# A pairwise-product tower: padded lookup tables and reordered first loads, transposing events of two groups, gathers released by units of products

## The chip, the cores and the metric

The kernel runs on one core of a Trainium2 chip. Its time is the device time of one execution in microseconds. Before the change three executions took 450.87, 451.19 and 454.69 us, a median of 451.19.

## The reference

There are 1024 samples with 32 fields each. A field's id picks a row of 64 floats from its table. For each of the 496 pairs of fields (first, second) one number comes out: the embedding of the first is multiplied by a 64x64 matrix of that pair, and the result is summed against the embedding of the second.

```python
e = stack([tbl_0[ids[:, 0]], ..., tbl_31[ids[:, 31]]], axis=1)      # 1024 x 32 x 64
p, q = e[:, ROW], e[:, COL]                                         # the 496 pairs
kp = einsum('bpj,ipj->bpi', p, kernel)                              # a 64x64 matrix per pair
z = sum(kp * q, axis=-1)                                            # 1024 x 496
h = concatenate([z, dense_ctx], axis=1)                             # + 16 columns = 512
h = maximum(h @ W_top1 + b_top1, 0); h = maximum(h @ W_top2 + b_top2, 0); y = h @ W_top3
```

All is float32. Tables have 1000, 1250, 12500 or 125000 rows.

## The kernel before

**Stages and units.** The batch is cut into four stages of 256 samples (`WIDTH`). Two fields form a group: 128 partitions hold the two 64-float embeddings, transposed, of 256 samples (`pair`). A stage has 62 units of products, 248 in all (`u`). A unit is four matmuls (function `products`, L535): two take the lower 64 partitions and two the upper, so that two run side by side in the array, and each writes 128 x 256 of a PSUM tile `kp`. Every float32 matmul of a product shows as two records, so a unit is x8 in the trace. VectorE multiplies each unit's `kp` by a pair of other embeddings and puts the product in `prod` (L481; at the six mixed units of a stage two smaller instructions, L491). There are three `kp` tiles: the products of unit u wait for VectorE to be done with unit u-3. After five or six units TensorE sums the products over the partitions (function `reductions`, L552, x40 or x48 in the trace), which makes columns of z.

**Transposing events.** A group reaches `pair` by an event (function `transpose_event`). GpSimd gathers four blocks of rows by an indirect DMA (L375: two blocks of 128 samples times two fields) into a ring of buffers `raw`; TensorE transposes the group in two instructions into the one PSUM tile `tr_ps` (L519); ScalarE copies it to `pair` (L393). The next event waits for that copy. The list `TRANSPOSE_AT` says before which unit each event stands in TensorE's program. There are 16 groups a stage and 64 events. With `RAW_RING` = 4, a gather starts when the event that used its buffer four groups earlier is done.

**Lookups.** In the first stage groups 0, 2 and 4 (`LOOKUP`) are not gathered: their six fields have tables of 1000 rows. Each table is loaded whole onto 125 partitions with 8 rows each (L338). VectorE compares the ids, which a broadcast load puts on all these partitions (L332), with the row numbers (`row_sb`, L341), and so makes one-hot matrices in the space of `prod` (L464, 16 instructions a group). TensorE multiplies tables by one-hots and has the transposed rows at once (L511, x32 in the trace).

**The start.** Each queue issues in program order. SyncE's: ids and row numbers of lookup 0, tables 0, ids 1, tables 1, first block of the products' matrices `k_sb` (`load_k(0)`, L321, 512 KB), ids 2, tables 2, blocks 1 and 2. ScalarE's: all ids for the gathers, the identity, the summing matrix `ones_sel`, and the dense columns (512 KB) that are added to z at a stage's end. TensorE's program starts with lookup 0, the event of group 1, lookup 1, unit 0, the event of group 3, unit 1, lookup 2, unit 2, the event of group 5, and unit 3. From unit 3 on comes the regular flow of units, events and sums. It ends with three dense layers (L573, L579, L586).

Of the kernel before, what the change touches and what calls it, by code (L numbers as in the profile page):

```python
# [27 lines left out]
RAW_RING = 4  # L28
# [3 lines left out]
STAGES = (1, 1, 1, 1)  # L32
# [167 lines left out]
def group_event(st, k):  # L200
# [31 lines left out]
def pairwise_tower(nc, dense, ids, hot_ids, row_no, tables, kd, ident_in, sel_in, w1, b1, w2, b2, w3, out):  # L232
    from contextlib import ExitStack
    ctx = ExitStack()
    with ctx:
# [13 lines left out]
        hot_ids_sb = sb("hot_ids_sb", [P, len(LOOKUP), 2, WIDTH], I32)  # L249
# [421 lines left out]
```

## Time and profile before

| | |
|---|---|
| profiled execution | 451.39 us, of which the span is 449.6 us |
| TensorE, matmul busy | 95% of the span |
| VectorE, ScalarE, GpSimd busy | 67%, 16%, 51% |
| chain that ended last: TensorE | 94% |
| granted TensorE clock, mean | 0.996 of full |

The span runs from the first to the last instruction. The chain that ended last is followed back from the last instruction; a share in it is time that the end hangs on. A matmul's record lasts longer than the engine is taken by it, since matmuls overlap; so the time of a run of matmuls is read as the difference between its start and the next run's start, as the chain gives it.

### The profile page before, as it was taken

What the parts mean: (1) busy time and instruction counts of PE and PEld (TensorE: products, weight loads), DVE (VectorE), ACT (ScalarE), POOL (GpSimd) and SP (SyncE); (2) the same over time, 40 slices, a digit from 0 to 9 for tenths busy, and PEclk for the clock granted to TensorE, in tenths of its full rate; (3) what the DMA queues carried; (4) which work ended last, traced back from release to release, by engine and by line L of the source; (5) the groups of instructions that cost most, each with busy time, mean ns of one, the idle gap of its engine ahead of it and who ended that gap; (6) DMA issues with size and microseconds to landing.
All of it is one profiled execution on the core that took longest, in us unless ns stands there. A gap on an engine that the chain in (4) does not pass through costs nothing.

```text
span 449.6 us, 10096 instructions
## 1 busy us (share of the span) xinstructions
PE 428.5 (95%) x4290; PEld 282.2 (63%) x4290; DVE 303.2 (67%) x324; ACT 70.6 (16%) x154; POOL 231.2 (51%) x248
## 2 busy tenths in 40 slices
PE   0769999999999999999999999999999999999997
PEld 0447666766676666767676676767676766664442
DVE  4466687786878686886888787877887787860000
ACT  1002211102021111011221110111210201101122
POOL 4775776556576656565767574747674300000000
PEclk9989999999999999999999999999999999999999
DMA  5663444342111111110111110111151000000000
GB/s 138 201 190 81 126 123 125 99 131 63 22 40 39 25 32 25 22 41 18 39 36 29 30 28 19 39 23 36 30 178 33 14 1 14 2 1 1 0 0 0
DMA packets 15316, 23.55 MB, mean 52 GB/s; under 512 B 5505, under 2 KB 7809, under 8 KB 15144
## 3 DMA queue, kind: packets, MB, share of 16 engines
q1 hardware_dynamic: 6884, 14.14, 10.4%
q0 software_dynamic: 7808, 8.01, 8.4%
q10 hardware_dynamic: 580, 0.76, 0.6%
q8 instruction: 34, 0.56, 0.5%
q14 instruction: 10, 0.08, 0.1%
HBM read 20.79 MB, written 0.00 MB: 46 GB/s over the span
## 4 chain that ended last, share of the span: by engine, by line
PE 94%; DMA 4%; issue 1%; SPq 1%; ACT 0%
PE kp L535 52%; PE z_ps L552 25%; PE kp L573 6%; PE tr_ps L519 5%; DMA k_sb<-in_tbl 4%; PE kp L579 3%; PE tr_ps L511 2%; PE kp L586 0%; SPq L338 0%; SPq L332 0%; ACT prod L437 0%; ACT pair L393 0%; SPq L341 0%
## 5 line engine op out<-in xcount | busy, mean ns | idle before, releaser
L481 DVE TENSOR_TENSOR prod<-kp,pair 128x1024 f32<-128x1024 f32 x224 | 259.1, 1217 | 83.7 <-PE kp L535 83.7
L375 POOL DMA_INDIRECT raw<-in_tbl,ids_sb x244 | 231.0, 947 | 121.6 <-issue 67.0
L535 PE MATMUL kp<-pair,k_sb 64*128 64x256 f32 x1984 | 238.8, 386 | 0.0
L535 PEld LDWEIGHTS kp<-pair,k_sb 64*128 64x128 f32 x1984 | 182.6, 186 | 42.1 <-DVE prod L481 11.3
L552 PE MATMUL z_ps<-prod,ones_sel 128*32 128x256 f32 x1984 | 117.0, 381 | 0.0
L552 PEld LDWEIGHTS z_ps<-prod,ones_sel 128*32 128x32 f32 x1984 | 59.5, 110 | 50.7 <-issue 10.7
L393 ACT ACTIVATE pair<-tr_ps 128x256 f32<-128x256 f32 x64 | 24.7, 385 | 247.5 <-PE tr_ps L519 218.5
L511 PE MATMUL tr_ps<-prod,k_sb 125*64 125x256 f32 x96 | 14.7, 473 | 17.7 <-DMA k_sb<-in_tbl 13.6
L491 DVE TENSOR_TENSOR prod<-kp,pair 128x512 f32<-128x512 f32 x48 | 30.0, 681 | 0.0
L573 PE MATMUL kp<-z_sb,k_sb 128*128 128x512 f32 x64 | 28.0, 596 | 0.0
L519 PEld LDWEIGHTS tr_ps<-ident,raw 128*128 128x128 f32 x122 | 12.3, 141 | 24.3 <-issue 23.3
L519 PE MATMUL tr_ps<-ident,raw 128*128 128x128 f32 x122 | 26.7, 301 | 0.5 <-DMA k_sb<-in_tbl 0.5
L464 DVE TENSOR_SCALAR prod<-hot_ids_sb,row_sb 125x256 f32<-125x256 int32 x48 | 15.1, 389 | 15.0 <-DMA hot_ids_sb<-in_hot_ids 8.5
L511 PEld LDWEIGHTS tr_ps<-prod,k_sb 125*64 125x64 f32 x96 | 9.3, 172 | 22.4 <-issue 18.9
L573 PEld LDWEIGHTS kp<-z_sb,k_sb 128*128 128x128 f32 x64 | 12.0, 190 | 15.2 <-issue 15.2
L405 ACT ACTIVATE pair<-pair 64x512 f32<-64x512 f32 x32 | 20.1, 628 | 0.8
L411 ACT ACTIVATE z_sb<-z_ps 128x256 f32<-128x256 f32 x12 | 4.6, 384 | 69.3 <-PE z_ps L552 69.3
L404 ACT ACTIVATE pair<-pair 64x256 f32<-64x256 f32 x32 | 13.1, 408 | 7.1 <-DVE prod L491 6.7
L579 PE MATMUL kp<-prod,k_sb 128*128 128x512 f32 x32 | 13.9, 592 | 0.0
L431 ACT ACTIVATE prod<-kp,b_sb 128x512 f32<-128x512 f32 x8 | 5.5, 687 | 37.5 <-PE kp L573 19.3
L579 PEld LDWEIGHTS kp<-prod,k_sb 128*128 128x128 f32 x32 | 6.1, 190 | 7.7 <-issue 7.7
L448 DVE TENSOR_TENSOR z_sb<-z_ps,z_sb 128x256 f32<-128x256 f32 x4 | 1.7, 417 | 5.5 <-PE z_ps L552 5.5
(9 smaller groups left out, 7.4 us busy)
## 6 DMA issues: line engine op xcount, KB each, us to landing
k_sb<-in_kd SPq DMA_DIRECT2D x15, 512.0 KB, 4.1
raw<-in_tbl,ids_sb POOLq DMA_INDIRECT x244
pair<-pair SPq DMA_DIRECT2D x32, 64.0 KB, 2.2
k_sb<-in_tbl SPq DMA_DIRECT2D x6, 250.0 KB
k_sb<-in_w SPq DMA_DIRECT2D x1, 1024.0 KB
hot_ids_sb<-in_hot_ids SPq DMA_DIRECT2D x3, 250.0 KB
z_sb<-in_dense ACTq DMA_DIRECT2D x1, 512.0 KB, 8.5
k_sb<-in_w SPq DMA_DIRECT2D x1, 512.0 KB
```

Source lines behind the costliest of these rows:

```text
L375: nc.gpsimd.indirect_dma_start(raw[:, r % RAW_RING, i, n, :], None, tables[f], bass.IndirectOffsetOnAxis(ap=ids_sb[:, 2 * b + i, f:f + 1], ...
L393: nc.scalar.activation(pair[:, group_place(st, k):group_place(st, k) + n, :], tr_ps[:, 0:n * WIDTH].rearrange("p (n w) -> p n w", n=n), AC ...
L405: nc.scalar.activation(pair[both, a:b + 1:b - a, :], pair[both, k + 1:k + 2, :].broadcast_to([64, 2, WIDTH]), ACT.Copy).then_inc(mixed_cop ...
L464: nc.vector.tensor_scalar(hot(i, n, c), hot_ids_sb[0:SMALL_P, i, n, :], row_sb[0:SMALL_P, c:c + 1], None, ALU.is_equal).then_inc(hot_ready, 1)
L481: nc.vector.tensor_tensor(prod[:, u % PROD_RING, :, :].rearrange("p q (i n) -> p (q i) n", i=UNIT_SLOTS), kp[u % KP_RING][:, :, :].rearran ...
L491: last = nc.vector.tensor_tensor(prod[:, u % PROD_RING, :, i * WIDTH:(i + 1) * WIDTH], kp[u % KP_RING][:, :, i * WIDTH:(i + 1) * WIDTH], p ...
L511: last = nc.tensor.matmul(tr_ps[64 * i:64 * i + 64, 0:WIDTH], table_sb[0:SMALL_P, lookup, i, c, :], hot(lookup, i, c), start=(c == 0), sto ...
L519: last = nc.tensor.transpose(tr_ps[:, to:to + P], raw[:, r % RAW_RING, i, :, :].rearrange("p a n -> p (a n)"), ident[:, :])
L535: last = nc.tensor.matmul(kp[u % KP_RING][:, q, i * WIDTH:(i + 1) * WIDTH], k_sb[rows, x, :], pair[rows, group_place(st, owner // 2), :], ...
L552: last = nc.tensor.matmul(z_ps[32 * g:32 * g + 32, :], ones_sel[:, 30 - col:62 - col], prod[:, u % PROD_RING, q, i * WIDTH:(i + 1) * WIDTH ...
L573: last = nc.tensor.matmul(dst[:, 0, :], w1_sb[:, c, n * P:(n + 1) * P], z_sb[:, c, h * ROWS:(h + 1) * ROWS], start=(c == 0), stop=(c == FC ...
L579: last = nc.tensor.matmul(dst[:, 0, :], w2_sb[:, c, n * P:(n + 1) * P], h1_sb[:, h, c, :], start=(c == 0), stop=(c == N1 - 1))
```

## The change

Four things are done. **One:** the six lookup tables come padded to 1024 rows in an array `small`, laid out with the partition first, and each lookup's two tables are one DMA onto 128 partitions. Ids and row numbers go to 128 partitions too. VectorE's comparison takes both fields in one instruction of 512 columns, 8 a lookup in the place of 16 of 256. **Two:** ScalarE's queue loads first the ids of stage 0 alone (32 KB of the 128 KB), then the identity and the summing matrix, then the rest of the ids; the dense columns go to SyncE's queue at unit 24. **Three:** from the second stage on an event transposes two groups (four transposes, one copy of 512 columns), at new places; `RAW_RING` is 6. **Four:** from the second stage on each group's gathers also wait until a number of units of products is done (`GATHER_AT`).

```diff
-RAW_RING = 4
+RAW_RING = 6
-STAGES = (1, 1, 1, 1)
+STAGES = (1, 2, 2, 2)
-SMALL_P, SMALL_C = 125, 8
+SMALL, SMALL_C = 1000, 8
+DENSE_AT = 24
-TRANSPOSE_AT = [0, 0, 0, 1, 2, 3, 7, 9, 13, 15, 20, 23, 25, 31, 36, 41, 43, 47, 52, 57, 61, 62, 66, 71, 74, 77, 82,
...
+TRANSPOSE_AT = [0, 0, 0, 1, 2, 3, 7, 9, 13, 16, 20, 23, 28, 31, 36, 41, 43, 52, 57, 66, 71, 82, 87, 98, 103, 114,
...
+GATHER_AT = [0, 0, 0, 0, 0, 0, 0, 0, 0, 0, 0, 0, 0, 29, 33, 38, 42, 43, 47, 52, 56, 57, 61, 68, 72, 73, 77, 84,
...
-                sp.dma_start(hot_ids_sb[0:SMALL_P, i, :, :],
-                             hot_ids[i:i + 1, :, :].broadcast_to([SMALL_P, 2, WIDTH])).then_inc(hot_ids_in[i], 16)
+                sp.dma_start(hot_ids_sb[:, i, :],
+                             hot_ids[i:i + 1, :].broadcast_to([P, 2 * WIDTH])).then_inc(hot_ids_in[i], 16)
             def load_tables(i):
-                for n in range(2):
-                    table = tables[2 * LOOKUP[i] + n].rearrange("(p c) e -> p c e", c=SMALL_C)
-                    sp.dma_start(table_sb[0:SMALL_P, i, n, :, :], table).then_inc(table_in[i], 16)
+                sp.dma_start(table_sb[:, i, :, :, :], small[:, i, :, :, :]).then_inc(table_in[i], 16)
...
+                if u == DENSE_AT:
+                    sp.wait_ge(kp_done, u + 1)
+                    sp.dma_start(z_sb[:, FC - 1, :], dense).then_inc(dense_in, 16)
...
             for r, (g, b) in enumerate(GATHER):
+                if b and not GATHER[r - 1][1]:
+                    pool.wait_ge(ids_rest_in, 16)
                 if r >= RAW_RING and EVENT_OF[r - RAW_RING] != (EVENT_OF[r - RAW_RING - 1] if r > RAW_RING else None):
                     pool.wait_ge(transposed, EVENT_OF[r - RAW_RING] + 1)
+                if GATHER_AT[r]:
+                    pool.wait_ge(kp_done, GATHER_AT[r])
...
-            act.dma_start(ids_sb[:, :, :], ids).then_inc(ids_in, 16)
+            act.dma_start(ids_sb[:, 0:WIDTH // P, :], ids[:, 0:WIDTH // P, :]).then_inc(ids_in, 16)
             act.dma_start(ident[:, :], ident_in).then_inc(consts_in, 16)
             act.dma_start(ones_sel[:, :], sel_in).then_inc(consts_in, 16)
-            act.dma_start(z_sb[:, FC - 1, :], dense).then_inc(dense_in, 16)
+            act.dma_start(ids_sb[:, WIDTH // P:, :], ids[:, WIDTH // P:, :]).then_inc(ids_rest_in, 16)
...
                 for c in range(SMALL_C):
-                    for n in range(2):
-                        nc.vector.tensor_scalar(hot(i, n, c), hot_ids_sb[0:SMALL_P, i, n, :],
-                                                row_sb[0:SMALL_P, c:c + 1], None,
-                                                ALU.is_equal).then_inc(hot_ready, 1)
+                    nc.vector.tensor_scalar(hot(i, c), hot_ids_sb[:, i, :], row_sb[:, c:c + 1], None,
+                                            ALU.is_equal).then_inc(hot_ready, 1)
```

TensorE's program from before unit 36 to unit 64, before (L535 is a product, x20 is five units; L519 transposes, L552 sums):

```order
L519 MATMUL tr_ps<-ident,raw 128x128 x2
L535 MATMUL kp<-pair,k_sb 128x256 x20
L552 MATMUL z_ps<-prod,ones_sel 32x256 x20
L519 MATMUL tr_ps<-ident,raw 128x128 x2
L535 MATMUL kp<-pair,k_sb 128x256 x8
L519 MATMUL tr_ps<-ident,raw 128x128 x2
L535 MATMUL kp<-pair,k_sb 128x256 x16
L552 MATMUL z_ps<-prod,ones_sel 32x256 x24
L519 MATMUL tr_ps<-ident,raw 128x128 x2
L535 MATMUL kp<-pair,k_sb 128x256 x20
L552 MATMUL z_ps<-prod,ones_sel 32x256 x20
```

And now (L531 transposes, L547 is a product, L564 sums):

```order
L531 MATMUL tr_ps<-ident,raw 128x128 x2
L547 MATMUL kp<-pair,k_sb 128x256 x8
L531 MATMUL tr_ps<-ident,raw 128x128 x4
L547 MATMUL kp<-pair,k_sb 128x256 x16
L564 MATMUL z_ps<-prod,ones_sel 32x256 x24
L547 MATMUL kp<-pair,k_sb 128x256 x20
L564 MATMUL z_ps<-prod,ones_sel 32x256 x20
L531 MATMUL tr_ps<-ident,raw 128x128 x4
L547 MATMUL kp<-pair,k_sb 128x256 x20
L564 MATMUL z_ps<-prod,ones_sel 32x256 x20
```

The event of two transposes before the sixth unit after it is gone, and one of four stands where one of two stood. Events now stand behind sums in nearly all places, and runs of five and six units are no longer cut.

SyncE's queue at the start, before (x2 are a lookup's two tables, `in_kd` the blocks of the products' matrices):

```order
L332 DMA hot_ids_sb<-in_hot_ids 125x512
L341 DMA row_sb<-in_row_no 125x8
L338 DMA k_sb<-in_tbl 125x512 x2
L332 DMA hot_ids_sb<-in_hot_ids 125x512
L338 DMA k_sb<-in_tbl 125x512 x2
L321 DMA k_sb<-in_kd 128x1024
L332 DMA hot_ids_sb<-in_hot_ids 125x512
L338 DMA k_sb<-in_tbl 125x512 x2
```

And now:

```order
L341 DMA hot_ids_sb<-in_hot_ids 128x512
L348 DMA row_sb<-in_row_no 128x8
L345 DMA k_sb<-in_small 128x1024
L341 DMA hot_ids_sb<-in_hot_ids 128x512
L345 DMA k_sb<-in_small 128x1024
L330 DMA k_sb<-in_kd 128x1024
L341 DMA hot_ids_sb<-in_hot_ids 128x512
L345 DMA k_sb<-in_small 128x1024
```

The order of this queue is the same up to unit 24; what differs is 128 partitions for 125 and one DMA for two.

## Rows read from the trace of the kernel before

**Rows 1.** The page's first and fourth part: busy time, and the chain that ended last.

```profile
PE 428.5 (95%) x4290; PEld 282.2 (63%) x4290; DVE 303.2 (67%) x324; ACT 70.6 (16%) x154; POOL 231.2 (51%) x248
...
PE 94%; DMA 4%; issue 1%; SPq 1%; ACT 0%
```

**Rows 2.** Timeline of the start: start us, us, engine, line, what, count [idle before <-releaser].

```profile
0.74 0.39 SPq L332 DMA_DIRECT2D hot_ids_sb<-in_hot_ids  x1
1.53 0.72 SPq L338 DMA_DIRECT2D k_sb<-in_tbl  x2
5.13 1.08 POOL L375 DMA_INDIRECT raw<-in_tbl,ids_sb  x1 [4.69 <-DMA ids_sb<-in_ids]
6.54 5.06 DVE L464 TENSOR_SCALAR prod<-hot_ids_sb,row_sb 125x256 f32<-125x256 int32 x16 [6.54 <-DMA row_sb<-in_row_no]
7.77 0.95 POOL L375 DMA_INDIRECT raw<-in_tbl,ids_sb  x1 [0.30 <-issue]
9.03 0.95 POOL L375 DMA_INDIRECT raw<-in_tbl,ids_sb  x1 [0.31 <-issue]
13.59 5.64 PE L511 MATMUL tr_ps<-prod,k_sb 125*64 125x256 f32 x32 [13.59 <-DMA k_sb<-in_tbl]
20.62 3.67 PE L511 MATMUL tr_ps<-prod,k_sb 125*64 125x256 f32 x32 [0.47 <-ACT pair L393]
30.46 5.36 PE L511 MATMUL tr_ps<-prod,k_sb 125*64 125x256 f32 x32 [3.67 <-issue]
37.19 3.08 PE L535 MATMUL kp<-pair,k_sb 64*128 64x256 f32 x26
```

**Rows 3.** Stretches of the start: us, busy of PE, PEld, DVE, ACT, POOL (count), PEclk, DMA share, GB/s.

```profile
14.00:16.00 2.00, 2.00 (x12) 1.30 (x10) 0.34 (x2) 0.00 (x0) 1.67 (x2) 1.00 0.44 145
16.00:18.00 2.00, 2.00 (x14) 1.22 (x13) 2.00 (x8) 0.00 (x0) 1.39 (x3) 1.00 0.38 138
22.00:24.00 2.00, 2.00 (x22) 1.26 (x18) 0.00 (x0) 0.00 (x0) 1.43 (x2) 1.00 0.98 249
32.00:34.00 2.00, 2.00 (x13) 1.36 (x11) 0.36 (x1) 0.00 (x0) 1.43 (x2) 0.50 0.43 143
```

**Rows 4.** The page's sixth part: DMA issues, count, KB each, median us from issue to landing.

```profile
k_sb<-in_kd SPq DMA_DIRECT2D x15, 512.0 KB, 4.1
...
pair<-pair SPq DMA_DIRECT2D x32, 64.0 KB, 2.2
...
k_sb<-in_kd SPq DMA_DIRECT2D x1, 256.0 KB, 3.1
```

**Rows 5.** The chain that ended last, in order of time: start us, us, what.

```profile
69.69 0.37 PE tr_ps L519 x2
70.06 5.86 PE kp L535 x48
75.92 2.73 PE z_ps L552 x48
...
178.99 4.73 PE kp L535 x40
183.71 2.30 PE z_ps L552 x40
...
186.38 1.93 PE kp L535 x16
188.31 0.37 PE tr_ps L519 x2
188.68 3.65 PE kp L535 x32
...
258.58 2.79 PE kp L535 x24
...
307.11 1.06 PE kp L535 x8
```

**Rows 6.** Groups of instructions by line in the regular flow (37.18 to 401.84 us): busy, mean ns | idle before.

```profile
L481 DVE TENSOR_TENSOR prod<-kp,pair 128x1024 f32<-128x1024 f32 x222 | 256.7, 1217 | 83.7 <-PE kp L535 83.7
```

**Rows 7.** Timeline of one transpose, its window closed before the second and opened after it.

```profile
371.39 0.33 PE L519 MATMUL tr_ps<-ident,raw 128*128 128x128 f32 x1
...
371.56 0.27 PE L519 MATMUL tr_ps<-ident,raw 128*128 128x128 f32 x1
```

**Rows 8.** The waits: engine, line waited for: us in total, times, longest us.

```profile
POOL raw L375 <- issue: 67.0, 219, 0.5
POOL raw L375 <- PE tr_ps L519: 49.8, 24, 2.8
```

**Rows 9.** Line L321, the loads of blocks: from issue to landing.

```profile
DMA to landing us min/median/max: 3.1/4.0/15.3
```

More of the change, by code:

```diff
@@ L201, in group_event @@
     return next(e for e, (s, first, n, raws) in enumerate(EVENT) if s == st and first <= k < first + n)
-TRANSPOSE_AT = [0, 0, 0, 1, 2, 3, 7, 9, 13, 15, 20, 23, 25, 31, 36, 41, 43, 47, 52, 57, 61, 62, 66, 71, 74, 77, 82,
-                87, 90, 93, 98, 103, 105, 109, 114, 119, 123, 124, 128, 133, 136, 139, 144, 149, 152, 155, 160, 165,
-                167, 171, 176, 181, 185, 186, 190, 195, 198, 201, 206, 211, 214, 217, 222, 227]
+TRANSPOSE_AT = [0, 0, 0, 1, 2, 3, 7, 9, 13, 16, 20, 23, 28, 31, 36, 41, 43, 52, 57, 66, 71, 82, 87, 98, 103, 114,
+                119, 128, 133, 144, 149, 160, 165, 176, 181, 190, 195, 206, 211, 222]
 assert len(TRANSPOSE_AT) == len(EVENT)
@@ L210 @@
            for u in range(UNITS) for s in unit_slots(u) for tile in SLOT[s] for g in groups_of(tile))
+GATHER_AT = [0, 0, 0, 0, 0, 0, 0, 0, 0, 0, 0, 0, 0, 29, 33, 38, 42, 43, 47, 52, 56, 57, 61, 68, 72, 73, 77, 84,
+             88, 89, 93, 100, 104, 105, 109, 114, 118, 119, 123, 130, 134, 135, 139, 146, 150, 151, 155, 162,
+             166, 167, 171, 176, 180, 181, 185, 192, 196, 197, 201, 208, 212]
+assert len(GATHER_AT) == len(GATHER)
+assert all(GATHER_AT[r] <= TRANSPOSE_AT[EVENT_OF[r]] for r in range(len(GATHER)))
 def events_at(u):
@@ L229, in dense_row, with pairwise_tower @@
     return 32 * (n // (32 - used)) + used + n % (32 - used)
-def pairwise_tower(nc, dense, ids, hot_ids, row_no, tables, kd, ident_in, sel_in, w1, b1, w2, b2, w3, out):
+def pairwise_tower(nc, dense, ids, hot_ids, row_no, small, tables, kd, ident_in, sel_in, w1, b1, w2, b2, w3, out):
     from contextlib import ExitStack
@@ L248, in pairwise_tower @@
         w3_sb = sb("w3_sb", [P, N2, 32])
-        hot_ids_sb = sb("hot_ids_sb", [P, len(LOOKUP), 2, WIDTH], I32)
+        hot_ids_sb = sb("hot_ids_sb", [P, len(LOOKUP), 2 * WIDTH], I32)
         row_sb = sb("row_sb", [P, SMALL_C])
@@ L260, in pairwise_tower, with hot @@
             "p (i n c e) -> p i n c e", i=len(LOOKUP), n=2, c=SMALL_C)
-        def hot(i, n, c):
-            at = (SMALL_C * n + c) * WIDTH
-            return prod[0:SMALL_P, HOT_UNITS * i + at // (2 * ROWS), at // ROWS % 2, at % ROWS:at % ROWS + WIDTH]
+        def hot(i, c):
+            return prod[:, HOT_UNITS * i + c // 2, c % 2, :]
         W_SLOTS = (FC * HID1 + N1 * HID2) // P
@@ L281, in pairwise_tower @@
         ids_in = sem("ids_in")
+        ids_rest_in = sem("ids_rest_in")
         consts_in = sem("consts_in")
@@ L506, in transpose_event @@
                 if lookup is not None:
-                    pe.wait_ge(table_in[lookup], 2 * 16)
+                    pe.wait_ge(table_in[lookup], 16)
                     for c in range(SMALL_C):
+                        pe.wait_ge(hot_ready, SMALL_C * lookup + c + 1)
                         for i in range(2):
-                            pe.wait_ge(hot_ready, 2 * (SMALL_C * lookup + c) + i + 1)
-                            last = nc.tensor.matmul(tr_ps[64 * i:64 * i + 64, 0:WIDTH],
-                                                    table_sb[0:SMALL_P, lookup, i, c, :], hot(lookup, i, c),
+                            last = nc.tensor.matmul(tr_ps[64 * i:64 * i + 64, 0:WIDTH], table_sb[:, lookup, i, c, :],
+                                                    hot(lookup, c)[:, i * WIDTH:(i + 1) * WIDTH],
                                                     start=(c == 0), stop=(c == SMALL_C - 1), skip_group_check=True)
@@ L616 @@
     tables = [tables[f] for f in field_at]
+    small = _np.zeros((2 * len(LOOKUP), P * SMALL_C, EMBED), _np.float32)
+    for i in range(len(LOOKUP)):
+        for n in range(2):
+            small[2 * i + n, 0:SMALL] = tables[2 * LOOKUP[i] + n]
+    small = small.reshape(len(LOOKUP), 2, P, SMALL_C, EMBED).transpose(2, 0, 1, 3, 4)
     pair_no = {}
@@ L649 @@
     ids = ids_in.reshape(BLOCKS, P, FIELDS).transpose(1, 0, 2)
-    hot_ids = _np.stack([ids_in[0:WIDTH, 2 * k:2 * k + 2].transpose(1, 0) for k in LOOKUP])
-    row_no = _np.arange(SMALL, dtype=_np.float32).reshape(SMALL_P, SMALL_C)
+    hot_ids = _np.stack([ids_in[0:WIDTH, 2 * k:2 * k + 2].transpose(1, 0).reshape(-1) for k in LOOKUP])
+    row_no = _np.arange(P * SMALL_C, dtype=_np.float32).reshape(P, SMALL_C)
     sel = _np.zeros((P, 64), _np.float32)
@@ L654 @@
     sel[64:128, 31] = 1.0
-    arrays = {"dense": dense_rows, "ids": ids, "hot_ids": hot_ids, "row_no": row_no, "ident": _np.eye(P, dtype=_np.float32), "sel": sel}
+    arrays = {"dense": dense_rows, "ids": ids, "hot_ids": hot_ids, "row_no": row_no, "small": small, "ident": _np.eye(P, dtype=_np.float32), "sel": sel}
     for f in range(FIELDS):
@@ L666 @@
     out = nc.dram_tensor("out_y", (HALVES, ROWS), _mybir.dt.float32, kind="ExternalOutput").ap()
-    pairwise_tower(nc, ap["dense"], ap["ids"], ap["hot_ids"], ap["row_no"], [ap[f"tbl_{f}"] for f in range(FIELDS)], ap["kd"],
+    pairwise_tower(nc, ap["dense"], ap["ids"], ap["hot_ids"], ap["row_no"], ap["small"], [ap[f"tbl_{f}"] for f in range(FIELDS)], ap["kd"],
                    ap["ident"], ap["sel"], ap["w1"], ap["b1"], ap["w2"], ap["b2"], ap["w3"], out)
```

3 lines of the change are left out of this document (1 added, 2 removed).

## The prediction

> **What bounds the kernel now.** I read the page's busy shares and its chain first: TensorE is busy for 95% of the span and holds 94% of the chain [rows 1]. So the end hangs on TensorE's program, and only two things can move it: time in which TensorE waits, and time that its own instructions take. VectorE and GpSimd count only where TensorE waits for them. The timeline of the start [rows 2] shows the waits: nothing runs on it before 13.59, when the first lookup's tables land; lookup 2 starts at 30.46 after 3.67 idle; unit 3, from which all is regular, starts at 37.19. I call that moment T3. Then the chain in order of time [rows 5] gives every run's own length, since its pieces are differences between starts.
>
> The median of the runs is 451.19; the profiled execution took 451.39, its span 449.6, so 1.8 lie around the span. The sum is made on the span, and 1.8 added.
>
> **Part one, the first loads.** The stretches [rows 3] tell why the tables are late. From 14 to 18 us, with ids and tables in SyncE's queue and gathers beside them, the share of the 16 DMA engines is 0.44 and 0.38 at 145 and 138 GB/s; from 22 to 24, in the 512 KB blocks of 128 partitions, it is 0.98 at 249. At 32 to 34 it is 0.43 again. So some six or seven of 16 engines work on a queue of 125-partition transfers and the gathers. The two DMAs of tables 0, 500 KB, are issued at 1.53 and landed at 13.59, 12 us, where a block of 512 KB in the regular flow lands in 4.1 [rows 2, 4].
>
> The Trainium skill ("DMA: Bandwidth & Descriptors", on why a DMA increments its semaphore by 16) says that a DMA from SyncE is spread over the largest number up to 16 that divides its slowest dimension, so 125 partitions get 5 engines and 128 all 16. By that rule the share of a queue of such transfers would be 0.31, and the trace's 0.38 with gathers beside it agrees.
>
> The price of a load on 128 partitions comes from [rows 4]: 512 KB land in 4.1 us, 256 KB in 3.1, so 2.1 fixed and 1.0 for every 256 KB. Ids 0 are issued at 0.74 [rows 2]: they land at 0.74 + 3.1 = 3.8. Tables 0 follow with 512 KB: 5.8. ScalarE's queue carries 224 KB beside it, at most 0.9 more: 6.7. I take 6.2. At the same rate the whole queue up to tables 2 (three times 256 KB of ids and 512 KB of tables and one block, 11 us of transfer) has landed by 0.74 + 2.1 + 11 + 0.9 = 15, ahead of its use below.
>
> VectorE starts comparing when ids and row numbers are in, at 4.3 instead of 6.54. Sixteen comparisons of 256 columns take 5.06 [rows 2], 0.32 each; eight of 512 columns lie between 8 x 0.32 = 2.6 (nothing grows with columns) and 5.06 (all does). I take 4.7, nearest the upper end. One-hots of the three lookups are then complete at 9.0, 13.7 and 18.4.
>
> TensorE starts lookup 0 at 6.2. The first lookup took 5.64 against 3.67 for the second, although the stretches at 14 to 18 show the granted clock at 1.00 [rows 2, 3]: its first records come at twice the distance. I leave this warm start as it is. It takes 0.7 for each of VectorE's eight comparisons, which come every 0.59, so it does not wait for them. From the start of lookup 0 to T3 before: 37.19 - 13.59 = 23.6. Of this, 3.67 were the idle time ahead of lookup 2 and 5.36 - 3.67 = 1.69 its slow pace after it, at a granted clock of 0.50, which is 1.2 GHz of 2.4 [rows 3]. Both go if nothing keeps TensorE waiting: 18.2 remain. T3 = 6.2 + 18.2 = **24.4**. Lookup 1 then starts at 6.2 + 7.0 = 13.2 and lookup 2 at about 19.4; its one-hots are ready at 18.4 and its tables at 15. Saving: 37.2 - 24.4 = **12.8**. Ends of the range: tables at 5.2 and everything else hidden gives T3 = 23.4; tables at 8.5 gives 26.7.
>
> **What is late next: the gathers.** GpSimd issues one gather every 1.25 us [rows 2], 5.0 a group, 13 groups for the first stage, and this pace does not change. It starts when the ids of stage 0 are in: 5.13 before, about 3.5 now for a quarter of the bytes. Its n-th group's last gather is issued at 3.5 + 5.0n - 1.25, and lands some 2.2 later, as a copy of 64 KB does [rows 4]. Group 8 is the sixth (groups 0, 2 and 4 are lookups): landed at 34.5. TensorE wants it behind unit 12, which by the runs of [rows 5] is T3 + 3.65 + 0.37 + 1.93 + 2.30 + 0.37 + 3.65 = T3 + 12.3 = 36.7. So this fits with 2.2 us to spare, and groups 6, 7 and 9 by the same working with 3 or more. Were T3 below 22.2, the gathers would be the bound.
>
> **Part two, dense columns.** 512 KB leave ScalarE's queue at the start (2 us of transfer at the rate above) and stand in SyncE's at unit 24, where the queue waits for unit 24's products anyway, ahead of a block of `k_sb` that is used 12 units later. Behind them in that queue stand that block and the copy for mixed fields of unit 25, which is wanted 20 units on. Costs nothing; without this cover, 2 us once.
>
> **Part three, events of two groups.** All of this is on TensorE's own path. By the program's order, behind unit 40 there were runs of 1, 2, 3, 4, 5 and 6 units 3, 3, 12, 9, 25 and 1 times, and 49 events. Now they are 0, 1, 0, 4, 28 and 9 times, one event of two transposes and 24 of four. Sums are unchanged. Run lengths are 1.06, 1.93, 2.79, 3.65, 4.73 and 5.86 [rows 5]. The first four rise by 0.86 a unit; the fifth and the sixth carry 0.2 and 0.5 more, which is the wait for VectorE (1217 ns a unit [rows 6], three tiles). So an event in the middle of six units was nearly free: 2.79 + 0.37 + 2.79 = 5.95 against 5.86. Behind a sum it costs its whole 0.37. Runs: 199.4 before, 201.7 now, **+2.3**. Events: 49 x 0.37 = 18.1 before. An event of four costs 0.37 and two more transposes. The second starts 0.17 after the first [rows 7], the upper bound, in which the first's uncovered weight load lies. The lower bound is the stream: 256 columns of a product take 0.86 / 4 = 0.216, so 128 take 0.108. I take 0.11, since later weight loads are covered as in the products: 0.59 an event, 14.5 in all, **-3.6**. Together -1.3; with 0.17 it is +1.6.
> The copy of 512 columns has three units at least before its first use, against one or none in stage 0. Between units 3 and 40 nine events stay, two of them cut other runs: -0.3. Mixed units inside longer runs make VectorE slower there: +0.2.
>
> **Part four, gathers released by units.** GpSimd waited now and then already (49.8 us for an event [rows 8]). Now a pair's second group is released ten units before its event. From unit 42 to the event at 52 TensorE's program takes 0.86 + 0.59 + 3.65 + 2.73 + 4.73 + 2.30 = 14.9, four gathers and their landing 5.0 + 2.2. So 7 us are spare. Queued behind the wait on GpSimd are only gathers of later groups, with later events. Nothing gained, nothing lost.
>
> **Sum:** -12.8 - 1.3 - 0.3 + 0.2 = -14.2. 449.6 - 14.2 + 1.8 = 437.2.
>
> **The Trainium skill** (the same page, "Anatomy of one DMA") gives 2.0 us and 436 GB/s for a transfer: by it ids and tables 0 would have landed at 0.74 + 2.0 + 1.8 = 4.5, the first lookup could start at the pace of VectorE's comparisons, at about 5, and the sum would be 1 us lower. No stretch of this trace moves more than 249 GB/s under a full share, so the rows' rate stands.
>
> **Rivals.**
> - *The bytes, not the partitions, were slow* (8%). For it: the rate at 14 to 18 us was only 140 GB/s. At that rate tables 0 (1.0 MB with all before and beside them) land at 9.2 and tables 2 at 24; lookup 2 waits, runs at the low clock as before, and T3 is 31: saving 6. Time 444. Against it: 249 GB/s a few us later in the same queue.
> - *The gathers become the bound* (12%). Before, with the engines full of loads at the start, a 512 KB block took up to 15.3 us to land against a median of 4.0 [rows 9]. If the sixth group lands 4.5 us later than 2.2 after its last issue, TensorE waits 2.3 us in stage 0. Time 439.5. Against it: the loads should be over by 17 us, the group's gathers come at 29 to 33.
> - *The new waits on GpSimd hold up the events* (2%, the other side: slower). The place is the transposing event, which waits for both groups. The second group's last gather starts 3.75 after its release, so an event stalls from 11.1 us (14.9 - 3.75) between last issue and landing; at 11.9 each of the 24 events stalls 0.8, which gives 456. Against it: a copy of 64 KB lands in 2.2 [rows 4].
> - *The change does less than it says* (2%): the table DMA is late for a reason of its own, such as the chip's first transfers. Time 450.
> The forecast has 76%, and 437.2 is its time.
>
> **Range:** 434.8 (T3 at 22.2, where the gathers would bound it, saves 2.2 more) to 442 (T3 at 26.7 adds 2.3 and a transpose of 0.17 adds 2.9; it takes in the gathers' case); that leaves out most of the 444 case and the last two. About 1% can be told from no change here: faster by over 1% 0.95, within 0.03, slower 0.02.
>
> **What would show it.** Right: lookup 0 starts at 5.5 to 7, no idle time ahead of lookup 2 and no granted clock under 1.00 there; unit 3 at 24 to 25; comparisons of 0.59; events of four at 0.59 in the chain, runs of six at 5.9; TensorE waiting for no gather. Wrong: an event piece longer than 0.7 or a gap ahead of L531, a DMA share of 0.4 in the first 10 us, idle stretches with the clock at 0.50.

## The result and the profile after

The changed kernel takes 444.39 us (median of ten executions, 442.79 to 445.31) against 451.5 for the kernel before beside it: a ratio of 0.9829, 95% interval 0.9801 to 0.9857. It is faster, by 7.1 us (under 2%) where 14 were forecast, and 2.4 us above the upper end of the range. The profiled execution took 443.84, its span 442.0; as before, 1.8 lie around the span.

The page's first and fourth part, changed kernel. They answer to [rows 1]: TensorE's share of the end has grown from 94% to 95%, and GpSimd's 1% is new in the chain.

```profile
PE 427.7 (97%) x4290; PEld 281.2 (64%) x4290; DVE 298.1 (67%) x300; ACT 66.9 (15%) x130; POOL 236.1 (53%) x248
...
PE 95%; DMA 3%; POOL 1%; issue 0%; DVE 0%; ACT 0%; DVEq 0%
```

Timeline of the start, changed kernel, with the columns of [rows 2]. L523 are the lookups, L531 transposes, L547 products, L389 gathers, L477 comparisons.

```profile
1.66 0.42 SPq L345 DMA_DIRECT2D k_sb<-in_small  x1
5.54 9.69 DVE L477 TENSOR_SCALAR prod<-hot_ids_sb,row_sb 128x512 f32<-128x512 int32 x24 [5.54 <-DMA row_sb<-in_row_no]
5.61 1.08 POOL L389 DMA_INDIRECT raw<-in_tbl,ids_sb  x1 [5.16 <-DMA ids_sb<-in_ids]
7.04 5.96 PE L523 MATMUL tr_ps<-prod,k_sb 128*64 128x256 f32 x32 [7.04 <-DMA ones_sel<-in_sel]
8.52 1.28 POOL L389 DMA_INDIRECT raw<-in_tbl,ids_sb  x1 [0.30 <-issue]
10.11 5.24 POOL L389 DMA_INDIRECT raw<-in_tbl,ids_sb  x1 [0.30 <-issue]
16.88 0.66 PE L531 MATMUL tr_ps<-ident,raw 128*128 128x128 f32 x2 [3.88 <-DMA raw<-in_tbl,ids_sb]
18.01 5.60 PE L523 MATMUL tr_ps<-prod,k_sb 128*64 128x256 f32 x32 [0.47 <-ACT pair L407]
26.04 3.67 PE L523 MATMUL tr_ps<-prod,k_sb 128*64 128x256 f32 x32
31.08 3.72 PE L547 MATMUL kp<-pair,k_sb 64*128 64x256 f32 x32
```

Lookup 0 starts at 7.04 where it started at 13.59, so the tables do come early. Then TensorE stands 3.88 us and waits for group 1's gathers, the fourth of which took GpSimd 5.24 us in the place of 0.95; and the second lookup, right after the wait, takes 5.60 in the place of 3.67. Unit 3, the T3 of the prediction, starts at 31.08, not at 24.4.

Stretches of the start, changed kernel, with the columns of [rows 3]:

```profile
8.00:10.00 2.00, 2.00 (x12) 1.14 (x10) 2.00 (x6) 0.00 (x0) 1.50 (x2) 1.00 1.01 409
12.00:14.00 2.00, 1.00 (x10) 0.39 (x6) 2.00 (x7) 0.38 (x1) 2.00 (x1) 1.00 1.03 394
14.00:16.00 2.00, 0.00 (x0) 0.00 (x0) 1.23 (x4) 0.00 (x0) 1.70 (x2) 0.78 0.22 85
14.50:14.75 0.25, 0.00 (x0) 0.00 (x0) 0.25 (x1) 0.00 (x0) 0.25 (x1) 1.00 0.33 131
14.75:15.00 0.25, 0.00 (x0) 0.00 (x0) 0.25 (x2) 0.00 (x0) 0.25 (x1) 1.00 0.01 0
15.00:16.00 1.00, 0.00 (x0) 0.00 (x0) 0.23 (x1) 0.00 (x0) 0.70 (x2) 0.56 0.00 0
18.00:20.00 2.00, 1.99 (x10) 1.23 (x12) 0.00 (x0) 0.00 (x0) 1.54 (x2) 0.50 0.14 31
```

The last two numbers of a row are the answer to [rows 3]: the 16 DMA engines are full, at 409 GB/s where 0.44 and 145 stood, until the loads are over at 14.75. From then until 16 they move nothing. The granted clock falls to 0.50, which is 1.2 GHz, after TensorE has stood idle, and lookup 1 starts at it.

The regular flow in order of time, changed kernel, to be read beside [rows 5]:

```profile
101.04 2.29 PE z_ps L564 x40
103.33 0.59 PE tr_ps L531 x4
103.92 4.73 PE kp L547 x40
...
155.94 0.59 PE tr_ps L531 x4
156.52 5.86 PE kp L547 x48
```

An event of four transposes takes 0.59, runs of five and six units 4.73 and 5.86, as forecast. From unit 3 to the first dense layer the flow takes 363.13 us, and took 364.65 before (unit 3 at 37.19, the layer at 401.84): 1.5 less, where 1.4 were forecast. So in the profile the whole error sits ahead of unit 3.

### The profile page after: what moved, and what is told of

The parts are those of the page before. It is cut to its first block, busy times and chain, and to the rows that moved or that the text cites. A ratio compares the mean times of both kernels' runs of the same rounds, so it can differ in the third digit from the quotient of the medians.

```text
span 442.0 us, 10049 instructions
## 1 busy us (share of the span) xinstructions
PE 427.7 (97%) x4290; PEld 281.2 (64%) x4290; DVE 298.1 (67%) x300; ACT 66.9 (15%) x130; POOL 236.1 (53%) x248
## 3 DMA queue, kind: packets, MB, share of 16 engines
q1 hardware_dynamic: 6736, 14.72, 10.7%
## 4 chain that ended last, share of the span: by engine, by line
PE 95%; DMA 3%; POOL 1%; issue 0%; DVE 0%; ACT 0%; DVEq 0%
PE kp L547 53%; PE z_ps L564 26%; PE kp L585 6%; PE tr_ps L531 4%; PE kp L591 3%; PE tr_ps L523 2%; DMA raw<-in_tbl,ids_sb 2%; DMA ids_sb<-in_ids 1%; POOL raw L389 1%; PE kp L598 0%; DVE prod L493 0%; ACT prod L451 0%; ACT pair L407 0%; DVEq L492 0%
## 5 line engine op out<-in xcount | busy, mean ns | idle before, releaser
L389 POOL DMA_INDIRECT raw<-in_tbl,ids_sb x244 | 235.9, 967 | 110.7 <-issue 66.9
L547 PE MATMUL kp<-pair,k_sb 64*128 64x256 f32 x1984 | 240.2, 387 | 0.1
L547 PEld LDWEIGHTS kp<-pair,k_sb 64*128 64x128 f32 x1984 | 181.9, 186 | 50.1 <-DVE prod L493 21.5
L564 PE MATMUL z_ps<-prod,ones_sel 128*32 128x256 f32 x1984 | 117.0, 381 | 0.0
L564 PEld LDWEIGHTS z_ps<-prod,ones_sel 128*32 128x32 f32 x1984 | 59.6, 110 | 50.7 <-issue 13.7
L407 ACT ACTIVATE pair<-tr_ps 128x512 f32<-128x512 f32 (+1 forms) x40 | 20.5, 513 | 147.7 <-PE tr_ps L531 128.5
L531 PE MATMUL tr_ps<-ident,raw 128*128 128x128 f32 x122 | 21.7, 292 | 3.9 <-DMA raw<-in_tbl,ids_sb 3.9
L531 PEld LDWEIGHTS tr_ps<-ident,raw 128*128 128x128 f32 x122 | 12.8, 142 | 18.5 <-issue 18.5
L523 PE MATMUL tr_ps<-prod,k_sb 128*64 128x256 f32 x96 | 15.2, 487 | 7.5 <-DMA ones_sel<-in_sel 7.0
L585 PEld LDWEIGHTS kp<-z_sb,k_sb 128*128 128x128 f32 x64 | 12.0, 190 | 15.2 <-issue 15.2
L523 PEld LDWEIGHTS tr_ps<-prod,k_sb 128*64 128x64 f32 x96 | 8.5, 178 | 13.6 <-DMA ones_sel<-in_sel 7.0
L477 DVE TENSOR_SCALAR prod<-hot_ids_sb,row_sb 128x512 f32<-128x512 int32 x24 | 9.7, 479 | 5.5 <-DMA row_sb<-in_row_no 5.5
```

The costliest lines, as they stand in the source:

```text
L389: nc.gpsimd.indirect_dma_start(raw[:, r % RAW_RING, i, n, :], None, tables[f], bass.IndirectOffsetOnAxis(ap=ids_sb[:, 2 * b + i, f:f + 1], ...
L407: nc.scalar.activation(pair[:, group_place(st, k):group_place(st, k) + n, :], tr_ps[:, 0:n * WIDTH].rearrange("p (n w) -> p n w", n=n), AC ...
L523: last = nc.tensor.matmul(tr_ps[64 * i:64 * i + 64, 0:WIDTH], table_sb[:, lookup, i, c, :], hot(lookup, c)[:, i * WIDTH:(i + 1) * WIDTH], ...
L531: last = nc.tensor.transpose(tr_ps[:, to:to + P], raw[:, r % RAW_RING, i, :, :].rearrange("p a n -> p (a n)"), ident[:, :])
L547: last = nc.tensor.matmul(kp[u % KP_RING][:, q, i * WIDTH:(i + 1) * WIDTH], k_sb[rows, x, :], pair[rows, group_place(st, owner // 2), :], ...
L564: last = nc.tensor.matmul(z_ps[32 * g:32 * g + 32, :], ones_sel[:, 30 - col:62 - col], prod[:, u % PROD_RING, q, i * WIDTH:(i + 1) * WIDTH ...
```

## The experiments

Two theories were set against each other. **A:** SyncE's loads now fill the 16 DMA engines, and the gathers land only when the loads are over (in its first form: GpSimd cannot even hand over its fourth gather before that). **B:** VectorE's comparisons, now in 512 columns and back to back until 15.2, keep GpSimd from handing over its gathers. The first shows in the DMA share above.

The second shows in that the long gather ends at 15.35, 0.12 us after the last comparison (5.54 + 9.69 = 15.23), but 0.6 us after the last byte of the loads. The three other profiles with a long gather agree: it ends at 15.35 (`loads_only`), 15.40 (`no_gate`) and 15.37 (`fill`), each time 0.12 or 0.13 after the last comparison, with the loads over by 15.0 at the latest. So the long instruction ends with the comparisons and not with the loads, and A's first form is out. What the loads have to do with it, and with the landing, is the question for the runs.

The Trainium skill ("SBUF — State Buffer", on SBUF's two separate sides) states a rule for B: GpSimd cannot write descriptors while a VectorE instruction holds the port that the two share.

### Fewer loads early: `k_late`

```diff
             load_tables(2)
+            sp.wait_ge(raw_in[0], 4 * 16)
             for j in range(1, K_AHEAD):
                 load_k(j)
```

> The changed kernel, with blocks 1 and 2 of k_sb issued only when group 1's gathers have landed. Theory A (the 16 DMA engines are full with SyncE's loads, so GpSimd's fourth gather cannot be handed over until they drain): the loads end at about 12.9 us instead of 15.35, the fourth gather's instruction ends by about 13 instead of 15.3, TensorE's wait for group 1 shrinks from 3.9 to 1 to 1.5 us, the clock falls less or not at all; unit 3 starts at 27 to 29 instead of 31.1, time 440.5 to 442.5. Theory B (VectorE's comparisons, back to back until 15.2 us, keep GpSimd from writing descriptors): nothing changes, the fourth gather still ends at 15.3, time 444.4.

Measured: 441.84 us (440.0 to 445.2), ratio 0.981 (0.9755 to 0.9865). Timeline of `k_late` (L390 gathers, L532 transposes, L524 lookups, L548 products):

```profile
7.08 1.22 POOL L390 DMA_INDIRECT raw<-in_tbl,ids_sb  x1 [0.30 <-issue]
10.19 1.28 POOL L390 DMA_INDIRECT raw<-in_tbl,ids_sb  x1 [0.30 <-issue]
13.22 0.44 PE L532 MATMUL tr_ps<-ident,raw 128*128 128x128 f32 x2 [0.49 <-ACT pair L408]
14.13 3.67 PE L524 MATMUL tr_ps<-prod,k_sb 128*64 128x256 f32 x32 [0.47 <-ACT pair L408]
25.37 2.86 PE L548 MATMUL kp<-pair,k_sb 64*128 64x256 f32 x24
...
35.47 0.41 PE L532 MATMUL tr_ps<-ident,raw 128*128 128x128 f32 x2 [1.78 <-DMA raw<-in_tbl,ids_sb]
```

With 1 MB less in the queue group 1 is in time, neither lookup 1 nor lookup 2 is slow, and unit 3 starts at 25.37, though the comparisons ran back to back until 15.3 as before and the fourth gather took 1.28. So in this profile theory B alone, by which nothing should have changed, falls. The trace is that of the shortest of the four runs, however. Two runs took 440.0 and 440.4 us at a mean granted clock of 1.0, the other two 443.3 and 445.2 at 0.996 and 0.992. In those two TensorE ran at the low clock somewhere, and no trace shows where: holding back 1 MB does not remove the loss every time. And gathers beside the comparisons still take 1.28, and GpSimd is behind: at 33.7 TensorE waits 1.8 us for group 7, the next bound.

### More loads late: `all_late`

```diff
             load_k(0)
+            sp.wait_ge(raw_in[0], 4 * 16)
             load_hot_ids(2)
```

> The changed kernel, with ids 2, tables 2 and blocks 1 and 2 of k_sb issued only when group 1's gathers have landed. Theory A: the engines are free from about 10.5 us, the fourth gather ends by 11.3 and has landed by 13, TensorE does not wait for it and keeps its full clock in lookup 1 (3.7 us instead of 5.6); tables 2 land by 18, before lookup 2 at 20; unit 3 starts at 25.0 and the time is 438.3. Theory B gives the same, since the comparisons pause at 12.0 too. If neither holds, the gather is slow for a cause of its own: 444 or more.

Measured: 443.5 us (442.6 to 444.4), ratio 0.9828 (0.9797 to 0.9859): 5 us off, a miss. The timeline of `all_late` shows why.

```profile
12.84 0.33 SPq L341 DMA_DIRECT2D hot_ids_sb<-in_hot_ids  x1
14.47 3.67 PE L524 MATMUL tr_ps<-prod,k_sb 128*64 128x256 f32 x32 [0.47 <-ACT pair L408]
21.60 0.41 PE L532 MATMUL tr_ps<-ident,raw 128*128 128x128 f32 x2 [2.39 <-DMA raw<-in_tbl,ids_sb]
23.82 4.50 PE L524 MATMUL tr_ps<-prod,k_sb 128*64 128x256 f32 x32
```

Group 1 was in time and lookup 1 fast, as expected. But the 1.75 MB held back then came in one go from 12.84 on and filled the engines again, at 410 GB/s from 18 to 20 us, and now TensorE could use group 3 only at 21.60. The last of its four gathers was off GpSimd's hands at 16.6, a us before the comparisons of lookup 2 began at 17.58, and took 5 us from there. So here the comparisons can have no part. It is a loss of the same kind, one group on, and it speaks for theory A and against holding back so large a lump.

### Comparisons of lookup 2 late: `dve_late`

```diff
                 dve.wait_ge(hot_ids_in[i], 16)
+                if i == 2:
+                    dve.wait_ge(raw_in[0], 4 * 16)
```

> The changed kernel, with VectorE's eight comparisons of lookup 2 held back until group 1's gathers have landed; the loads are as they were. Theory A (full DMA engines): the fourth gather still takes over 5 us and ends at about 15.3; the comparisons are then done by 20, ahead of lookup 2; time 444.4. Theory B (VectorE blocks GpSimd): the comparisons pause at 12.0 us, the fourth gather ends at about 12.1 and lands at 13 to 14, unit 3 starts at 25.5 to 28, time 439 to 441.5.

Measured: 442.01 us (440.8 to 443.6), ratio 0.978 (0.9749 to 0.981). Timeline of `dve_late`:

```profile
5.51 6.52 DVE L479 TENSOR_SCALAR prod<-hot_ids_sb,row_sb 128x512 f32<-128x512 int32 x16 [5.51 <-DMA row_sb<-in_row_no]
10.08 1.28 POOL L389 DMA_INDIRECT raw<-in_tbl,ids_sb  x1 [0.31 <-issue]
11.66 1.19 POOL L389 DMA_INDIRECT raw<-in_tbl,ids_sb  x1 [0.30 <-issue]
13.15 0.94 POOL L389 DMA_INDIRECT raw<-in_tbl,ids_sb  x1 [0.30 <-issue]
15.93 0.66 PE L533 MATMUL tr_ps<-ident,raw 128*128 128x128 f32 x2 [2.67 <-DMA raw<-in_tbl,ids_sb]
```

Both theories get a part, and both expectations missed: 442.0 lies between them. The long gather instruction is gone, and a gather takes 1.28 beside comparisons and 0.94 without. Yet group 1's fourth gather, off GpSimd's hands at 11.4, lets TensorE start only at 15.93, 4.6 us later, where a gather of the regular flow lands in a median of 2.4 by the page. In this profile, that of the longest run (443.6), unit 3 starts at 30.86, next to the changed kernel's 31.08. So without the long instruction the full engines alone still bring nearly the whole loss.

### Narrow comparisons, on both sides: `narrow_alone` and `narrow`

```diff
-                    nc.vector.tensor_scalar(hot(i, c), hot_ids_sb[:, i, :], row_sb[:, c:c + 1], None,
-                                            ALU.is_equal).then_inc(hot_ready, 1)
+                    for n in range(2):
+                        half = slice(n * WIDTH, (n + 1) * WIDTH)
+                        nc.vector.tensor_scalar(hot(i, c)[:, half], hot_ids_sb[:, i, half], row_sb[:, c:c + 1],
+                                                None, ALU.is_equal).then_inc(hot_ready, 1)
```

(The lines by which TensorE waits for each half, as before the change, are left out here.) `narrow_alone` is this on the changed kernel, `narrow` on `k_late`.

> The changed kernel with all its loads early and VectorE's comparisons in 256 columns each. It tells whether the loads alone hold up group 1. Theory A (full DMA engines delay the landing): the four gathers are issued at 0.95 us each by 10.6, but land only when the loads have, at 15 to 16; TensorE waits 2 us or more for them, the clock falls, unit 3 starts at 29.5 to 31, time 442.5 to 444. Theory B (the comparisons of 512 columns were all of it): group 1 lands by 12.5 to 13.5, unit 3 starts at 25.6, time 438.5 as in narrow.

> The kernel with blocks 1 and 2 held back (k_late), with VectorE's comparisons in 256 columns each again, 16 a lookup. In k_late gathers beside the comparisons of 512 columns took 1.28 us each instead of 0.95. If the width of the comparison does it, they take 0.95 now as in the kernel before, GpSimd is 2 us ahead by group 7, the wait of 1.8 us for its gathers is gone and the time is 1.8 us under k_late's, about 438.2 to 440. If it is the full DMA engines that slow each gather's instruction, they still take 1.2 to 1.3 while loads are under way, and the time is k_late's or longer.

Measured: `narrow_alone` 441.41 us (439.9 to 441.6), ratio 0.977 (0.9728 to 0.9811), unit 3 at 28.7; `narrow` 438.52 us (438.1 to 438.7), ratio 0.9712 (0.9698 to 0.9726), unit 3 at 25.6. Timeline and one stretch of `narrow_alone`:

```profile
9.77 0.94 POOL L389 DMA_INDIRECT raw<-in_tbl,ids_sb  x1 [0.30 <-issue]
15.28 0.50 PE L533 MATMUL tr_ps<-ident,raw 128*128 128x128 f32 x2 [2.00 <-DMA raw<-in_tbl,ids_sb]
16.26 4.95 PE L525 MATMUL tr_ps<-prod,k_sb 128*64 128x256 f32 x32 [0.47 <-ACT pair L407]
```

```profile
10.00:12.00 2.00, 2.00 (x12) 1.03 (x10) 2.00 (x8) 0.00 (x0) 1.65 (x2) 1.00 1.06 409
14.00:16.00 2.00, 0.50 (x2) 0.20 (x2) 2.00 (x8) 0.18 (x1) 1.40 (x2) 0.87 0.46 146
```

This separates the two. VectorE is busy with comparisons all the time (2.00 of 2.00) and the engines are full (1.06), and yet the gather's instruction takes 0.94: so it is the 512 columns that stretch a gather on GpSimd, neither comparisons as such nor the full engines. And group 1's fourth gather, handed over at 10.7, is used at 15.28, as the loads end: so the full engines delay the landing by themselves. The loss is somewhat smaller than A's expectation (442.5 to 444, unit 3 from 29.5 on) and far from B's 438.5. The timed medians go from 444.4 to 441.8 with the loads held back, to 441.4 with narrow comparisons, and to 438.5 with both. Either remedy alone leaves an interval that overlaps the changed kernel's (0.9755 to 0.9865 and 0.9728 to 0.9811 against 0.9801 to 0.9857), so its 2.5 or 3 us are not shown by the timed runs; both together are clear of it (0.9698 to 0.9726), with four runs within 0.7 us. For the wide comparisons the trace agrees with the rule for B in the Trainium skill, "SBUF — State Buffer" (1.28 against 0.94). No run here shows why the narrow ones, which keep VectorE as busy, leave the gather at 0.94.

In `narrow` GpSimd is ahead enough that the wait of 1.8 us for group 7 is gone too.

### The clock: `fill`

```diff
+                if e == 1:
+                    for c in range(SMALL_C):
+                        for i in range(2):
+                            nc.tensor.matmul(kp[2][64 * i:64 * i + 64, 0, 0:WIDTH], table_sb[:, 0, i, c, :],
+                                             hot(0, c)[:, i * WIDTH:(i + 1) * WIDTH],
+                                             start=(c == 0), stop=(c == SMALL_C - 1), skip_group_check=True)
                 for r in raws:
```

> The changed kernel, with lookup 0's 16 matmuls repeated into an unused PSUM tile while TensorE waits for group 1 (32 more records, results not used). If the slow lookup 1 (5.6 us against 3.7) comes from the clock that falls to 0.50 in the idle time, it is back at 3.7, group 1's transposes at 0.44, and unit 3 starts at 29.0 instead of 31.1: 442.3. If the pace has another cause (data, one-hots late), it stays 444.4 or more.

Measured: 441.78 us (441.0 to 443.6), ratio 0.9787 (0.9749 to 0.9826). Timeline of `fill` (L529 is the added work):

```profile
13.93 3.67 PE L529 MATMUL kp<-prod,k_sb 128*64 128x256 f32 x32 [0.49 <-ACT pair L407]
17.53 0.44 PE L537 MATMUL tr_ps<-ident,raw 128*128 128x128 f32 x2
18.44 3.67 PE L523 MATMUL tr_ps<-prod,k_sb 128*64 128x256 f32 x32 [0.47 <-ACT pair L407]
```

Useless work in the gap brings lookup 1 from 5.60 back to 3.67. So some 2.2 us of the loss (1.93 of the lookup, 0.22 of the transposes) are the low clock after the idle time, not late data. Unit 3 starts at 29.58 against 31.08, since the added work itself ends 0.65 after the point at which the changed kernel had group 1.

### The parts alone: `loads_only`, `events_only`, `no_gate`, `dense_first`

`loads_only` is the changed kernel with `STAGES`, `TRANSPOSE_AT` and `RAW_RING` of before and no `GATHER_AT`. `events_only` is the kernel before with those four of the change. `no_gate` is the changed kernel with this left out:

```diff
-                if GATHER_AT[r]:
-                    pool.wait_ge(kp_done, GATHER_AT[r])
```

and `dense_first` has the dense columns where they were (their load at unit 24 is left out):

```diff
             act.dma_start(ones_sel[:, :], sel_in).then_inc(consts_in, 16)
+            act.dma_start(z_sb[:, FC - 1, :], dense).then_inc(dense_in, 16)
```

> The changed kernel's padded tables, first loads and dense columns (parts one and two), with the events, the ring of four and no release by units as before. If the parts add up, this is the changed kernel plus what the events of two groups saved by the chain's runs (1.5 us): 445.9, unit 3 at 31 as in the changed kernel. If the ring of six matters at the start (gathers of groups 8 and on held back by a ring of four), 447 or more with waits for gathers in stage 0.

Measured: 446.86 us (446.5 to 447.4), ratio 0.9898 (0.9883 to 0.9913); unit 3 at 32.4, the flow behind it 364.7 us, as in the kernel before. It is 1 us over the expectation, and unit 3 is 1.3 late: in this profile the third gather, at 8.53, was the long one, with 6.82 us.

> The kernel before with the events of two groups, their places, the ring of six and the release by units (parts three and four), the first loads as before. By the runs of the chain it saves 1.4 to 1.6 us: 450.1 against 451.6 of the kernel before, ratio 0.9966. Rival: longer runs of products bring more waits for VectorE than the chain's sums say: no gain, ratio 1.000 or above.

Measured: 449.04 us (448.0 to 450.6), ratio 0.9944 (0.9924 to 0.9963); unit 3 at 37.1, as in the kernel before, the flow 363.1. By the profiles' spans it gains 1.6 us (448.0 against 449.6), all of it in the flow. The timed runs say a little more, 1.7 to 3.4 us by the interval, whose near end is just beyond the expected ratio of 0.9966; where more than 1.6 would come from, the profile does not show. The mean granted clock gives a hint: it is 1.0 in three of the six runs (448.0 to 448.3 us), 0.992 to 0.996 in the other three (449.8 to 450.6) and in all twelve of the kernel before beside them.

> The changed kernel without the gathers' wait for units of products. Forecast: no difference (444.4), since the waits had 7 us to spare and the gathers' earlier start hinders nobody. Rival: gathers bunched after an event disturb the loads of k_sb in the same engines: above 445.

Measured: 443.46 us (442.1 to 445.9), ratio 0.9819 (0.9805 to 0.9833), against 0.9829 with the waits: no difference can be told, as forecast. The flow takes 363.1 with and without them.

> The changed kernel with the dense columns (512 KB) back in ScalarE's queue at the start, where the kernel before had them. Theory A (full engines): the loads end 1.5 to 2 us later, group 1 lands at 17 to 18 instead of 16.5, unit 3 starts 1 to 2 us later, time 445.5 to 446.5. If moving them was free either way, as the forecast said: 444.4.

Measured: 443.93 us (443.0 to 444.7), ratio 0.9841 (0.9803 to 0.9879). Theory A's expectation missed: 512 KB more at the start cost nothing that can be measured. In its one profile the DMA share stays at 0.90 from 15 to 16 us, where the changed kernel's is 0, but group 1 was used at 15.95, earlier than in the changed kernel's (16.88), whose long gather instruction did not occur here. So the landing does not follow the loads' end to the microsecond.

### Further on: `best` and `best_warm`

`best` holds block 2 back separately from block 1 in `narrow`; `best_warm` adds a warm-up on a tile that VectorE sets to zero (that line is left out).

```diff
             for j in range(1, K_AHEAD):
+                if j > 1:
+                    sp.wait_ge(raw_in[j - 1], 4 * 16)
                 load_k(j)
```

```diff
+            pe.wait_ge(warm, 1)
+            for i in range(8):
+                nc.tensor.matmul(kp[2][:, 0, 0:WIDTH], z_sb[:, 0, 0:P], z_sb[:, 0, 0:WIDTH], start=True, stop=True)
             pe.wait_ge(consts_in, 2 * 16)
```

> narrow, with block 2 of k_sb issued only when group 3's gathers have landed, block 1 as there behind group 1's. It should be narrow's time (438.5) or up to 0.3 less, since in narrow group 3 already landed just in time; if block 2 now comes too late for unit 8, 439 or more.

> best, with eight matmuls on a zeroed tile ahead of lookup 0 (results not used), so that TensorE has been active before. Lookup 0 took 6.0 us against 3.6 of the later ones. If that is the clock at the start, it now takes 3.6 to 4.5, bounded by the comparisons at 10.9 us; then TensorE waits for group 1's gathers to about 12.5, unit 3 starts near 24.7 instead of 25.6: time 437.6. If the first lookup is slow because of its data, nothing changes: 438.5.

Measured: `best` 438.7 us (438.3 to 438.9), ratio 0.9721 (0.9684 to 0.9758), the same as `narrow`. `best_warm` 437.64 us (437.4 to 439.0), ratio 0.9704 (0.9663 to 0.9745); the intervals overlap. Timeline of `best_warm`:

```profile
6.93 4.27 PE L533 MATMUL tr_ps<-prod,k_sb 128*64 128x256 f32 x32
13.23 0.41 PE L541 MATMUL tr_ps<-ident,raw 128*128 128x128 f32 x2 [2.03 <-DMA raw<-in_tbl,ids_sb]
```

Lookup 0 takes 4.27, where it takes 5.04 in `best` and 5.6 to 6.5 in the other profiles: at least a part of its slowness was a matter of the engine's activity before it. But TensorE now waits 2.03 for group 1 instead of 0.94, and unit 3 starts at 25.3 as against 25.1 in `best`. The time came as expected, but not by an earlier unit 3, so that agreement is luck; that the warm-up shortens the whole is not shown. The gathers are now the bound: `narrow`, `best` and `best_warm` are faster than both the kernel before and the changed one.

## Why the prediction was right and wrong

**The step that failed** is "what is late next: the gathers", with the load price before it. It took a pace of 1.25 us a gather that "does not change" and a landing of 2.2, asked when the sixth group would be in and found 2.2 us to spare; the first group, whose gathers are issued while the loads run, was never set against its use. Beside wide comparisons a gather took 1.28 us and at times 3.7 to 6.8 in the place of 0.95, and beside full engines its data came 4.6 us after it left GpSimd (`narrow_alone`, `dve_late`). The terms, on the profile of the changed kernel, from the forecast's T3 of 24.4 to 31.08:

- Lookup 0 starts at 7.04, not 6.2: +0.8. The load price was too low at the start: tables 0, issued at 1.66, landed 5.2 later at 6.9, and `ones_sel` in ScalarE's queue, which the sum did not list as a wait, at 7.0.
- Lookup 0 itself takes 5.96, not 5.64: +0.3.
- The wait for group 1: 3.88, of which 0.47 for ScalarE's copy was there before: **+3.4**. In this profile the long gather instruction ended it, at 15.35, and the data moved after 16. Without it the full engines would have kept TensorE until 15.3 to 15.9 all the same (`narrow_alone`, `dve_late`); so about 1 us is the long instruction's own. The row of 22 to 24 in [rows 3] had two gathers beside a share of 0.98, but no row said when such a gather lands, and none had comparisons of 512 columns.
- The low clock behind that wait: 5.60 - 3.67 and 0.22: **+2.2**. The forecast took away the same cost ahead of lookup 2 and did not see that any new wait would bring it back. `fill` shows it.

Together 6.7, and T3 is 6.7 late.

**Sizes that were off and mattered.** GpSimd started at 5.61, not 3.5: the ids for stage 0 are a quarter of the bytes but came no sooner (5.16 against 4.69 in [rows 2]), beside fuller engines. VectorE started at 5.54, not 4.3. The rate was taken at 256 KB a us, with a stretch of 249 GB/s for support; with 128 partitions it is 409. That no stretch of the trace of before moves more than 249 GB/s under a full share was read too narrowly; this one does, at a share of 0.92:

```profile
20.00:22.00 2.00, 1.52 (x16) 0.95 (x16) 0.61 (x3) 0.39 (x1) 1.42 (x2) 1.00 0.92 298
```

The Trainium skill's 436 GB/s ("DMA: Bandwidth & Descriptors", "Anatomy of one DMA", where it stands for DMAs issued by GpSimd) was the nearer one for the rate. The estimate by that section of 4.5 for the landing of tables 0 was the farther one: 6.9 was measured, against 6.2 in the forecast. The comparisons take 9.69 for 24, 0.40 each and not 0.59: 256 columns more cost only 0.08. The lower end of the bounds (0.32) was the nearer, and the choice of the upper was a guess. The range's ends miss their own terms a little: 437.2 - 2.2 is 435.0, and 437.2 + 2.3 + 2.9 is 442.4; 444.39 lies above either.

**What held.** The tables come early: lookup 0 starts 6.5 us earlier, at a DMA share of 1.0 in the place of 0.4, and with the dense columns back at the start too (7.05 in `dense_first`). That this is the 128 partitions fits both numbers; one DMA in the place of two came with them, and no run separates the two. The wait ahead of lookup 2 and its slow clock went: it takes 3.67 without idle time. The events: 0.59 each, runs as read from [rows 5], 1.5 us in all against 1.4, shown by the flow in `events_only` and `loads_only`. The gates on the gathers and the move of the dense columns cost and bring nothing that can be measured, by `no_gate` and `dense_first`.

**The rivals.** "The gathers become the bound" had 12%. It named the right resource and the full engines as its reason, but the sixth group instead of the first, without the clock: 439.5 where 444.4 came. Set against the first group its own delay of 4.5 us gives 3.5 + 3.75 + 2.2 + 4.5 = 13.95 for the landing, against a use at 6.2 + 6.1 = 12.3 (before, group 1's transposes stood 6.1 behind the start of lookup 0): 1.6 of waiting, and with the 1.7 us that an idle gap had cost in [rows 2] 440.5. With the measured wait of 3.4 it would have been 442.3. "The bytes, not the partitions, were slow" (8%) had 444, next to the measured 444.4, and that is luck: its mechanism, a rate of 140 GB/s and a lookup 2 that waits, is the opposite of the 409 GB/s and the 3.67 without idle time that the trace shows.

**Open.** Why a single gather at times keeps GpSimd for 3.7 to 6.8 us (in the profiles of the changed kernel, `loads_only`, `no_gate` and `fill`) and at other times not (`dve_late`, `dense_first`). It ended with the comparisons each time. It occurred only with comparisons of 512 columns back to back until 15.2 and SyncE's loads in full flow until after 14 us; in `k_late`, with the same comparisons, and in `narrow_alone`, with the same loads, it did not. That both are needed is likely but rests on one profile of each kernel. Which part of the loss the two longer runs of `k_late` kept, and why `dense_first` was no slower, stay open too.

## What to carry to other kernels

When a load is made faster, ask what shares its engines, and compare each transfer in flight with the moment of its own first use, the earliest one first; it is the small, urgent transfer (here four gathers of 32 KB each) that a full queue hurts. A wait on TensorE can cost more than its length, since the work behind it may run at the low clock: behind 3.88 us idle lookup 1 took 1.93 longer, behind 2.00 in `narrow_alone` it took 1.28 longer, and behind 2.03 in `best_warm` it kept its 3.67. Price both, or fill the gap. Loads that are held back can hit the next urgent transfer: 1.75 MB let go at once moved the loss on to group 3 (`all_late`), 1 MB did not (`k_late`), and letting its blocks go one by one brought nothing more (`best`).

## What was not expected of the hardware

Comparisons of 512 columns stretch each gather's instruction on GpSimd from 0.94 to 1.28 us; comparisons of 256 columns, back to back as well, do not. In four profiles one gather instruction lasted 3.7 to 6.8 us and ended 0.12 or 0.13 us after the last comparison of a back-to-back row, with the DMA engines already empty. A gather handed over at 10.7 us under a DMA share of 1.0 was used at 15.28, where gathers in the regular flow land in a median of 2.4 us by the changed kernel's page. Sixteen DMA engines moved 409 GB/s over 2 us in the transfers of 128 partitions, against 145 in those of 125.
